# First expert layer: shared experts in chunks, routed experts on gathered rows

## The diff under test

The dense loop now computes the two shared experts only. In it each chunk also gets, for its 512 rows and for both chosen experts, a slot (the rank of the row among those of that expert, from running counts), and GpSimd scatters the normalized rows to DRAM, into a region per expert. Then tables give for each of 39 tiles of 256 rows its expert and its place; the eight routed experts run on these tiles with the expert's weights picked at run time, results go to DRAM, and a last loop over the 32 row tiles gathers two result rows per token and adds them, times their gates. The weight preparation is cut into 24 thirds of an expert plus a lag of five, 29 steps of six parts: two steps per chunk, six steps over the first 36 gathered tiles (one part per tile), seven over the 32 gather tiles. Of the 14 groups of each third GpSimd clips nine, VectorE five. Apart from this, the last attention (`block1`) holds normalized rows in six buffers where it had four, and its VectorE makes the rows of three tiles ahead at the start of a step.

The diff, cut to its core (removed lines are in the functions above):

```diff
+    SLOTS = 9
+    THIRDS = 3 * E1
+    ROUND_LAG, CLIP_LAG, TURN_LAG = 3, 4, 5
+    STEPS = THIRDS + TURN_LAG
+    SUBS = 6
+    POOL_CLIPS = 9
...
+    def plan(self, banks):
+
+        return ring([("m", j, i) for j in range(self.THIRDS) for i in range(4)], banks)
...
+    def vector(self, dve, j, sub, bk):
+
+        if sub == 0 and self.real(j - self.CLIP_LAG):
+            self.clipped_v(dve, j - self.CLIP_LAG)
+        if sub < 2 and self.real(j - self.TURN_LAG):
+            self.scaled(dve, j - self.TURN_LAG, sub)
+        if sub in (2, 3) and self.real(j):
+            self.extreme(dve, j, sub == 3)
+        if sub == 4 and self.real(j) and j % 3 == 2:
+            self.scales(dve, j // 3)
+        if sub >= 4 and self.real(j - self.TURN_LAG):
+            for i in (0, 1) if sub == 4 else (2, 3):
+                self.low(dve, j - self.TURN_LAG, i, bk)
+
+    def scalar(self, act, j, sub, bk):
+        if self.real(j - self.ROUND_LAG) and sub < 5:
+            self.rounded(act, j - self.ROUND_LAG, range(3 * sub, min(3 * sub + 3, self.PART)))
+        if sub >= 2 and self.real(j - self.TURN_LAG):
+            self.high(act, j - self.TURN_LAG, sub - 2, bk)
+
+    def gpsimd(self, pool, j, sub):
+        if self.real(j - self.ROUND_LAG) and sub > 0:
+            self.clipped(pool, j - self.ROUND_LAG, range((sub - 1) * self.POOL_CLIPS // 5, sub * self.POOL_CLIPS // 5))
+
+    def tensor(self, pe, j, sub, bk):
+        if sub >= 2 and self.real(j - self.TURN_LAG):
+            self.turn(pe, j - self.TURN_LAG, sub - 2, bk)
...
+    def counted(self, dve, c):
+
+        v, top = self.core.nc.vector, self.top
+        v.tensor_reduce(self.sum[:, :], top.mask[:, :, :].rearrange("p u e -> p e u"), AX.X, ALU.add).then_inc(self.s_cum.sem, 1)
+        dve.wait_ge(self.s_cum.sem, self.s_cum.value(c, 0))
+        v.tensor_tensor(self.cum[:, (c + 1) % 2, :], self.cum[:, c % 2, :], self.sum[:, :], ALU.add).then_inc(self.s_cum.sem, 1)
...
+    def vector(self, dve, c, bk, job, slot, share):
+
+        v, n, top = self.core.nc.vector, [0], self.top
+
+        def then(ins):
+            ins.then_inc(self.s_at.sem, 1)
+            dve.wait_ge(self.s_at.sem, self.s_at.value(c, n[0]))
+            n[0] += 1
+
+        ts = slice(c * U, (c + 1) * U)
+        rank, mp, sl = self.rank[:, :, :], self.mp[:, :, :], self.sl[:, ts, :]
+        dve.wait_ge(bk.full(job), bk.n_full(0, job))
+        v.tensor_tensor(rank, bk.tile(job)[:, 0:U * E1].rearrange("p (u e) -> p u e", e=E1),
+                        self.per_expert[:, 0:1, :].to_broadcast([P, U, E1]), ALU.add).then_inc(bk.drained(job), 1)
+        dve.wait_ge(bk.drained(job), bk.n_out(0, job))
+        then(v.tensor_tensor(mp, rank, top.mask[:, :, :], ALU.mult))
+        then(v.tensor_reduce(sl[:, :, 1], mp, AX.X, ALU.max))
+        then(v.tensor_reduce(self.total[:, :], mp, AX.X, ALU.add))
+        then(v.tensor_tensor(sl[:, :, 0], self.total[:, :], sl[:, :, 1], ALU.subtract))
+        then(v.tensor_copy(slot[:, ts, :], sl))
+        eq = self.eq[:, :, :, :]
+        then(v.tensor_tensor(eq, self.rank[:, :, :].unsqueeze(2).to_broadcast([P, U, 2, E1]),
+                             sl.unsqueeze(3).to_broadcast([P, U, 2, E1]), ALU.is_equal))
+        then(v.tensor_tensor(eq, eq, top.gates[:, :, :].unsqueeze(2).to_broadcast([P, U, 2, E1]), ALU.mult))
+        then(v.tensor_reduce(share[:, ts, :], eq, AX.X, ALU.add))
...
+        def routed_step(i):
+
+            return 2 * CHUNKS + i // ew.SUBS, i % ew.SUBS
+
+        first_gathered = 2 * CHUNKS + 6
+        gathered = [(first_gathered + n // ew.SUBS, n % ew.SUBS) for n in range((ew.STEPS - first_gathered) * ew.SUBS)]
+
+        def gathered_steps(t):
+            return gathered[t * len(gathered) // TILES:(t + 1) * len(gathered) // TILES]
...
+            order += [(n, t) for n, t in (("rx", i + 2), ("rp", i + 1), ("ry", i - 1)) if 0 <= t < MTILES]
...
+                def scatter(c):
+                    done(pool, pl.s_at, c, pl.SLOTS_AT - 1)
+                    for t in range(c * U, (c + 1) * U):
+                        for i in range(2):
+                            pool.indirect_dma_start(out=a["rows0_in"],
+                                                    out_offset=bass.IndirectOffsetOnAxis(ap=slot[:, t, i:i + 1], axis=0),
+                                                    in_=xn[:, t % (XC * U), :], in_offset=None).then_inc(s_sc.sems[c % XC], 16)
+
+                for k in range(-3, CHUNKS + 1):
+                    if 0 <= k + 3 < CHUNKS:
+                        rstd(k + 3)
+                    if 0 <= k - 1 < CHUNKS:
+                        scatter(k - 1)
+                    if 0 <= k < CHUNKS:
...
+                        full(pool, "ry", t - 3)
+                    nc.gpsimd.tensor_tensor(rul[:, t % 3, :], ruu[:, t % 3, :], ruh[:, t % 3, :], ALU.subtract).then_inc(d_ul.sem, 1)
+                    if t < 36:
+                        ew.gpsimd(pool, *routed_step(t))
+                for t in range(MTILES - YO, MTILES):
+                    dma(pool, d_yo, t, YO)
+                pool.wait_ge(pl.s_table, pl.PACKED_AT)
+                for t in range(TILES):
+                    if t >= GATHERS:
+                        done(pool, s_hr, t - GATHERS, 1)
+                    for i in range(2):
+                        pool.indirect_dma_start(out=yg[:, t % GATHERS, i, :], out_offset=None, in_=a["rows_out"],
+                                                in_offset=bass.IndirectOffsetOnAxis(ap=pl.packed[:, t, i:i + 1], axis=0))\
+                            .then_inc(d_yg.sems[t % GATHERS], 16)
+                    for j, n in gathered_steps(t):
+                        ew.gpsimd(pool, j, n)
 
...
+                for i in range(-2, MTILES + 1):
+                    t = i + 2
+                    if t < MTILES:
+                        full(act, "rx", t)
+                        if t >= 2:
+                            full(act, "rp", t - 2)
+                        nc.scalar.copy(rxh[:, t % 2, :, :].rearrange("p k t -> p (k t)"), bank("rx", t)[:, :]).then_inc(d_xh.sem, 1)
+                    t = i + 1
+                    if 0 <= t < MTILES:
+                        full(act, "rp", t)
+                        if t >= 2:
+                            out(act, "rp", t - 2)
+                        nc.scalar.activation(rsil[:, t % 2, :], bank("rp", t)[:, 0:MT], ACT.Silu, scale=1 / WS)\
+                            .then_inc(d_sil.sem, 1)
+                    if 0 <= i < 36:
+                        ew.scalar(act, *routed_step(i), bk)
+                    if 0 <= t < MTILES:
+                        out(act, "rp", t)
+                        if t >= 3:
+                            full(act, "ry", t - 3)
+                        nc.scalar.copy(ruh[:, t % 3, :], ruu[:, t % 3, :]).then_inc(d_uh.sem, 1)
+                    t = i - 1
+                    if t >= 0:
+                        full(act, "ry", t)
+                        if t >= YO:
+                            dma(act, d_yo, t - YO, YO)
+                        nc.scalar.activation(yo[:, t % YO, :, :].rearrange("p b d -> p (b d)"), bank("ry", t)[:, :], ACT.Copy,
+                                             scale=1 / WS).then_inc(bk.drained(("ry", t)), 1)
+                for t in range(TILES):
+                    for j, n in gathered_steps(t):
+                        ew.scalar(act, j, n, bk)
...
+                    if 0 <= k + 2 < CHUNKS:
+                        offset(k + 2)
+                    if 0 <= k + 1 < CHUNKS:
+                        low(k + 1)
+                    if k >= 0:
+                        top.vector(dve, k, bank("g", k), rb[:, :].unsqueeze(1).to_broadcast([P, U, R]), bk, ("g", k), 0)
+                        done(dve, top.s_g, k, 0)
+                        pl.counted(dve, k)
+                        for s in range(S):
+                            gated(k, s)
+                        for s in range(S):
+                            split(k, s)
+                        for n in range(ew.SUBS):
+                            ew.vector(dve, 2 * k, n, bk)
+                        pl.vector(dve, k, bk, ("rank", k), slot, share)
+                        add(k)
+                    if 0 <= k + 4 < CHUNKS:
+                        stats(k + 4)
+                    if k >= 0:
+                        for n in range(ew.SUBS):
+                            ew.vector(dve, 2 * k + 1, n, bk)
+                pl.tables(dve, bk, ("tot",))
+                for i in range(-2, MTILES):
+                    t = i + 2
+                    if t < MTILES:
+                        done(dve, d_xh, t, 0)
+                        v.tensor_tensor(rxl[:, t % 2, :, :].rearrange("p k t -> p (k t)"), bank("rx", t)[:, :],
+                                        rxh[:, t % 2, :, :].rearrange("p k t -> p (k t)"), ALU.subtract)\
+                            .then_inc(bk.drained(("rx", t)), 1)
+                    t = i + 1
+                    if 0 <= t < MTILES:
```

(167 more changed lines are left out.)

736 lines of the change are left out of this document (413 added, 323 removed).

## The program it belongs to

```python
# first expert layer; E = 8 routed, 2 shared, D = 256, H = 128
def _expert(xf, w1, w3, w2):
    return jax.nn.silu(xf @ w1) * (xf @ w3) @ w2
logits = xf @ router_w + router_b
topk_vals, topk_idx = jax.lax.top_k(logits, BEST_K)            # BEST_K = 2
sparse = jnp.full_like(logits, -jnp.inf)
sparse = sparse.at[jnp.arange(T)[:, None], topk_idx].set(topk_vals)
gates = jax.nn.softmax(sparse, axis=-1)
routed = jax.vmap(_expert, in_axes=(None, 0, 0, 0))(xf, routed_w1, routed_w3, routed_w2)
routed_out = jnp.einsum('etd,te->td', routed, gates)
shared_out = jax.vmap(_expert, in_axes=(None, 0, 0, 0))(xf, shared_w1, shared_w3, shared_w2).sum(axis=0)
return (routed_out + shared_out).reshape(B, S, D)

# weights of the last expert layer, prepared in the same stage (8 experts, FFN = 896)
def qgroup(w):                                                  # groups of 128 values, 15 levels
    wmax, wmin = jnp.max(w2, -1, keepdims=True), jnp.min(w2, -1, keepdims=True)
    scales = jnp.clip(wmax - wmin, 1e-05, None) / QMAX
    base = jnp.clip(jnp.round(-wmin / scales), 0.0, QMAX)
    return (jnp.clip(jnp.round(w2 / scales) + base, 0.0, QMAX) - base) * scales
```

## The kernel as it stood

| | |
|---|---|
| median of 3 runs | 2673.09 us (2670.55 to 2677.24) |
| profiled execution | 2665.65 us |
| its span in the trace | 2663.9 us |
| TensorE busy over the span | 71% |
| VectorE | 59% |
| ScalarE | 46% |
| GpSimd | 49% |
| mean granted TensorE clock | 0.895 of full speed |

### Its profile

How to read it: one execution, slowest core, us unless ns; L and a number is a source line. 1 busy time by engine, 2 the same in 40 slices (tenths; PEclk the granted TensorE clock), 3 DMA queues, 4 the chain that set the end, 5 groups by cost and what they waited for, 6 DMA issues and landing times. The chain is left out here.

```text
span 2663.9 us, 53971 instructions
## 1 busy us (share of the span) xinstructions
PE 1900.7 (71%) x17660; PEld 1375.8 (52%) x17661; DVE 1568.6 (59%) x3296; ACT 1217.4 (46%) x2889; POOL 1317.9 (49%) x1502
## 2 busy tenths in 40 slices
PE   3899973667777666588627888888503999999950
PEld 2677761433444433355415566666403888888840
DVE  3777753666766676466667888888511333333323
ACT  2677742444444545255334655556301444444420
POOL 5565560554433554234316877877463333333346
PEclk9999996888988888799858999999856999999985
DMA  4765523111222111500100000000035411111135
GB/s 124 206 171 154 146 74 102 54 42 59 73 76 76 40 50 62 207 0 0 39 7 1 1 1 1 1 1 1 7 146 196 177 39 39 39 39 39 39 117 152
DMA packets 126818, 186.34 MB, mean 70 GB/s; under 512 B 74320, under 2 KB 100944, under 8 KB 119392
## 3 DMA queue, kind: packets, MB, share of 16 engines
q1 hardware_dynamic: 107776, 143.15, 16.6%
q0 software_dynamic: 7680, 20.98, 2.5%
q10 hardware_dynamic: 11232, 20.45, 2.3%
HBM read 95.37 MB, written 89.19 MB: 69 GB/s over the span
## 5 line engine op out<-in xcount | busy, mean ns | idle before, releaser
L970 POOL TENSOR_SCALAR ew_stage<-ew_stage,ew_lowest,ew_highest 128x128 f32<-128x128 f32 x336 | 285.6, 862 | 335.9 <-ACT ew_stage L963 335.9
L2435 POOL TENSOR_TENSOR ex_ul<-ex_u,ex_uh 128x256 f16<-128x256 f32 x273 | 182.9, 670 | 365.7 <-ACT ex_uh L2474 365.7
L2524 DVE SCALAR_TENSOR_TENSOR ex_u<-ex_silu,ex_scales,bank 128x256 f32<-128x256 f32 x273 | 131.3, 481 | 234.5 <-ACT ex_silu L2469 176.1
L963 ACT ACTIVATE ew_stage<-ew_stage,ew_round,ew_inv_scale 128x128 f32<-128x128 f32 x336 | 134.4, 482 | 159.2 <-DVE ew_highest L943 159.2
L2474 ACT CAST ex_uh<-ex_u 128x256 f16<-128x256 f32 x273 | 110.5, 405 | 202.5 <-DVE ex_u L2524 201.3
L219 PE MATMUL bank<-ex_weights,ex_uh 128*128 x546 | 149.0, 273 | 20.2 <-POOL ex_ul L2435 20.1
L2469 ACT ACTIVATE ex_silu<-bank,ex_scales 128x256 f32<-128x256 f32 x273 | 129.2, 473 | 69.8 <-PE bank L221 67.2
L2588 PE MATMUL bank<-ex_xh,ex_weights 128*128 128x256 f16 x546 | 150.0, 275 | 12.8 <-issue 7.1
L986 PE MATMUL bank<-ident,ew_stage 128*128 128x128 f32 x336 | 61.5, 305 | 132.5 <-ACT ew_turned L997 60.2
L2589 PE MATMUL bank<-ex_xl,ex_weights 128*128 128x256 f16 x546 | 149.5, 274 | 0.0
L220 PE MATMUL bank<-ex_xl,ex_weights 128*128 128x256 f16 x546 | 149.4, 274 | 0.0
(11 more groups left out here) (382 smaller groups left out, 6284.6 us busy)
## 6 DMA issues: line engine op xcount, KB each, us to landing
qr<-a_qr SPq DMA_DIRECT2D x32, 1024.0 KB, 4.5
ew_stage<-in_L_ffn_w SPq DMA_DIRECT2D x24, 896.0 KB, 8.9
wx<-ew_turned SPq DMA_DIRECT2D x8, 2240.0 KB, 7.8
ex_weights<-wx SPq DMA_DIRECT2D x8, 2240.0 KB, 8.8
a_srel<-qr SPq DMA_DIRECT2D x64, 256.0 KB, 4.7
expert_rows_in<-a_zero_rows SPq DMA_DIRECT2D x6, 1664.0 KB, 15.2
ex_rows<-expert_rows_in ACTq DMA_DIRECT2D x39, 256.0 KB, 2.7
expert_rows_out<-ex_y ACTq DMA_DIRECT2D x39, 256.0 KB, 2.0
```

The costliest lines, as they stand in the source:

```text
L963: self.core.nc.scalar.activation(self.st[:, g, :], self.st[:, g, :], ACT.Identity, bias=self.magic[:, :], scale=self.inv[:, g:g + 1]).then ...
L970: self.core.nc.gpsimd.tensor_scalar(self.st[:, g, :], self.st[:, g, :], self.lo[:, g:g + 1], self.hi[:, g:g + 1], ALU.max, ALU.min).then_i ...
L2435: nc.gpsimd.tensor_tensor(ul[:, j % SL, :], uu[:, j % SL, :], uh[:, j % SL, :], ALU.subtract)\
L2524: nc.vector.scalar_tensor_tensor(uu[:, j % SL, :], sil[:, j % SL, :], sc[:, j // FB, FB + j % FB:FB + j % FB + 1], bk.tile(("p", j))[:, MT ...
```

## Expected

Engines wait in turns, so time follows the fullest engine's work plus waits. Chunks, tiles, gathers, tables and start sum to 642 us against 640; with 12 us off the last attention, 2673 + 2 - 12 = 2663 us, range 2610 to 2725.

## Measured

New time over old: 0.9665, so faster.

The changed kernel takes 2583.86 us (2579.81 to 2586.32) against 2672.12 us of the kernel before: ratio 0.9665, 95% interval 0.9646 to 0.9683, or 88 us less. The profiled execution has a span of 2581.2 us and a mean granted TensorE clock of 0.856 (before 0.895).

The account below looks back on a forecast made before the run.

Parts of the forecast that it names:

- The chunk: First expert layer's dense loop: falls from 80 us to 40 us a chunk, 322 us for eight.
- VectorE's work: Chunk loop: after losses and gains, VectorE is left with about 35 us a chunk, less in the first chunks.
- The allowance of 5 us a chunk for waits: Chunk loop: waits on top of VectorE's about 35 us, in the 40 us taken for a chunk.
- The three passes over 512 columns: Chunk loop: VectorE loses three passes of 0.69 us for each of eight experts, 16.5 us a chunk.
- the clips and ranks: Chunk loop: VectorE gains clipping and ranks, an estimated 5 us a chunk.
- what the weight preparation takes off: Chunk loop: VectorE loses a third of an expert's weight preparation, a pair of extremes alone being 4.0 us.
- nothing was full: Old chunk of 80 us: TensorE busy 56, VectorE 55, ScalarE 38, GpSimd 37 us; engines wait in turns.
- Matmuls saved are paid back elsewhere: First expert layer: matmuls saved on TensorE are paid for by stages other engines pace, 642 us against 640.
- The tiles: The 39 gathered tiles: ScalarE's passes, roundings and copies about 3.5 us a tile; taken as 4.5 us, 175 us in all.
- The gathers: Gather stage, GpSimd's alone: 64 gathers with idle 81 us, 45 clippings 39 us, together 120 us.
- The last attention: New place of normalized rows removes TensorE's 22.2 us wait over 19 tiles; about 0.4 us a tile stays, 12 us.
- The way to the other side: Weight steps: VectorE and TensorE wait over two banks; chunk 45 us, tile 5.2 us, kernel 2730 us; slower had chance 0.38.

## Afterwards

### Why the prediction was too small in size, and right in direction by luck

The forecast was 2663 us, 10 us less than before, in a range of 2610 to 2725; the kernel takes 2584 us, 88 us less than before, and outside the range. The direction was luck: the forecast had the first expert layer 2 us slower and drew its whole gain from the last attention, with a chance of 0.47 for faster, while the layer became 76 us faster. The main cause of the gain is the new order of the last layer's weight preparation, with its steps lagging over nine buffers, which the forecast priced only as work moved from one engine to another. With the dense experts kept, the loops written out, the last attention new, and of the new preparation only this order, the kernel takes 2615.76 us, ratio 0.9781; about 43 us of that are the order's. The parts, in the order in which they were added, by the ratios:

| part | ratio with it | us of 2673 |
|---|---|---|
| chunk loops written out | 0.9976 | 6 |
| order and lags of the preparation, with the last attention (about 9 us) | 0.9781 | 52 |
| small operations batched, 5 of 14 clips on VectorE | 0.9763 | 5 |
| gathering | 0.9665 | 26 |

The split depends on that order: with gathering in place, undoing the batching costs 29 us (2613.12 us) and undoing the clips 27 us (2611.35 us). Gathering with the old preparation was not tried.

1. **The chunk: forecast 40 us, measured 32.** This is the step that failed. The eight chunks with their longer start were put at 330 us and took 259, 71 of the 78 us by which the stage was overestimated. The term that was mis-sized is VectorE's work: put at 35 us a chunk, it is 28. The allowance of 5 us a chunk for waits was right (4.6 us). The three passes over 512 columns that fall away (16.9 us, forecast 16.5) and the clips and ranks that come (4.7 us, forecast 5) were right too; wrong was what the weight preparation takes off. The forecast's sum leaves about 8.5 us a chunk for it, and the trace has 16.8: the small operations of the scales fall from 8.0 to 1.7 us a chunk (304 operations with 63.7 us before, 96 with 22.2 us after, five of eight experts' in the loop), the pairs of extremes by 4.0, the scaling by 3.6, and the split of the turned weights by 2.9, the last two by more than a third because the lagging steps fall behind the loop. The normalized rows also moved to ScalarE (1.4 us). With the scales split again, 21 us more of VectorE's work made the loop 24 us longer; with VectorE's clips moved to GpSimd, 8 us less of it did not make it shorter, so that VectorE is not the only limit.

2. **What set the time before was read as work, not as a queue.** The forecast said that nothing was full and that engines waited in turns, and then went on with sums of work. The sign was in the trace of the kernel before: ScalarE idle 159.2 us before its roundings, until VectorE had the scales. Each engine runs its list in order, so the experts' own operations stood behind these. With the dense experts and only the new order, without batching or moved clips, TensorE, VectorE and ScalarE are as busy as before (451, 442 and 301 us), yet TensorE's waits fall from 188 to 133 us and the loop from 640 to some 585 us. The idle time did not turn into gain one for one: with batching and clips added, the wait for the scales is 5.4 us instead of 159.2, but all waits of ScalarE fall only from 336 to 275 us, 51 of which are now waits for the store of the turned weights, which have one buffer.

3. **Matmuls saved are paid back elsewhere: right, though not by the engine named.** TensorE is busy 289 us instead of 451, and without the weight preparation both forms take the same, 2373.9 us gathered and 2368.7 us dense. Tiles (128 us), gathers (94 us) and join (14 us) then use up what the chunks save. The tiles were forecast at 175 us from ScalarE's work of 3.5 us a tile and took 157; ScalarE is busy 2.8 us a tile and TensorE 3.1. The join took 14 us (forecast 17).

4. **Why gathering still pays 26 us.** The preparation adds 236 us to the dense form (2604.75 less 2368.72, the latter one execution) and 210 us to the gathered one (2583.86 less 2373.93, the latter one execution). In the dense loop TensorE goes from 357 busy of 364 us to 441 of 576, with waits of 135 us. In the gathered form the steps lie in loops where engines stand idle: TensorE in the chunks (142 of 259 us) and in the gathers (25 of 134), VectorE in the tiles (99 of 157). That this room is what saves the 26 us is read from busy times; no run shows it by itself.

5. **The gathers: 120 us forecast, 134 measured.** The counts, 64 gathers and 45 clips, were right, but a gather takes GpSimd 1.08 us instead of 0.97, a clip 0.89 us instead of 0.86, and there is a wait of 4.5 us for the last results; issue took 12.2 us, not the 19 counted. Without the preparation the same gathers take 0.95 us each. The Trainium skill, page "GPSIMD Engine Reference", section 1 (Specifications), says that GpSimd's SBUF interfaces are shared with VectorE and that they contend with some of its instructions. This trace agrees as far as it goes: the gathers take longer where VectorE also works on the weights; no run separates VectorE's part from that of the other engines.

6. **The last attention: 12 us forecast, 8 to 11 measured.** 22.2 us of waits over 19 tiles vanished and 15.9 us came back at the next two places, which makes about 10 us over 32 tiles. With that part undone the kernel takes 2591.68 us, 8 us more by the time and 11 by the ratio.

7. **The way to the other side did not happen.** It was that VectorE and TensorE wait for each other in every weight step, since two banks carry the turned weights. In three chunks of the changed kernel TensorE does wait 31 us for scaled weights and 6 us for VectorE to empty a bank of turned ones, but it has the time; VectorE, the fullest engine there, waits 6 us in the same 93 us.

### What to carry to other kernels

When two jobs are woven into one loop, look first at the idle time in front of the woven job's operations on the engines it shares: where an engine runs its list in order, the main job's operations stand behind it. How much of it can be won is another matter; here 159 us of it went and the loop became some 54 us shorter, as other waits grew. Put each step of the side job a few steps behind the one that it needs before moving work between engines. Price a sparse form with everything it is woven with, and price it alone too: here it was worth nothing alone and 26 us beside the side job. Where many small dependent operations stand on the engine that sets the pace, count them; here their number cost more than their width.

### What was not expected of the hardware

A reciprocal takes 241 ns on 128x14 and 416 ns on 128x42, and the operation that bounds and scales the ranges (a maximum and a product) 196 and 216 ns: three times the columns for 1.1 to 1.7 times the time. The Trainium skill, page "VectorE: DVE Perf Modes", section "The TRN2 errata — SBUF-src ops pay a fixed extra latency per instruction", states a fixed cost per instruction, and the rows agree.

The granted clock is 0.89 of full speed in the chunk loop of the kernel before, where TensorE is busy 451 of 640 us, and 0.72 in that of the changed kernel, where it is busy 142 of 259 us; in the dense form without the preparation, busy 357 of 364 us, it is 0.99. A transpose of the weights takes 369 ns on average in the changed kernel and 305 ns before. So a part of the work taken from TensorE is lost again. That it costs nothing here is likely, as VectorE is the fullest engine of the chunks, but no run shows it.
